# A graph network's weighing stage: plain scatter into a table ordered by destination block, read back and summed by one-hot products

## The edit

`weigh` no longer merges rows nor adds them in DRAM. Every slot has a row of its own in one table, `dst_rows_dram`, of 132 words (528 bytes): 128 values and the last four fields of the slot's record, the last of them minus the destination's number within its block of 128 nodes. The table is ordered by part of the slots (groups 0 to 93, 94 to 147, 148 to 181, 182 to 207) and within a part by destination block, padded to 54, 34, 26 and 20 sets of 8 tiles: 134 in all. Once a part's rows have landed, SyncE loads its sets, ScalarE turns the destination numbers into one-hots as relu(1 - (n + dl)^2), TensorE forms the products with the rows, transposed, and VectorE adds them to the block's columns in `vals`. The first part's sets begin at group 96.

The places in the table are counted in three stages: `place_and_project` counts edges by part and block (one more small product a tile), `load_records` turns the counts into starts, and `score` ranks each slot within its block by a running table in PSUM (`ranks_of`, `own_rank`, `dst_slot`). The table is zeroed while placing runs: 94 pieces instead of 20, about 72 MB (137216 rows of 528 bytes) instead of 12.8 MB. `middle` takes the sums from `vals` without loads, additions or transposes. Several buffers move into `vals` and the unused third of `tab`.

```diff
+BOUNDS = (0, 94, 148, 182, NT // G)
+DG = (54, 34, 26, 20)
+DT = 2 * G
+W = F + 4
@@ place_and_project
-                for acc in c.acc_dram:
-                    ...
+                with sp.Fori(0, NW - 2) as i:
+                    ...
+                    for j in range(2):
+                        sp.dma_start(pieces[:, bass.ds((2 * i + j) * PIECE, PIECE)], c.fill[:, :]).then_inc(c.s_azero, 16)
+                    dve.tensor_tensor(ohd[:, b], ..., ALU.is_equal).then_inc(s_dblk, 1)
+                    dve.tensor_tensor(part[:, b], ..., ALU.is_ge).then_inc(s_part, 1)
+                    for k in range(PG):
+                        ins = pe.matmul(psp[0:PARTS, 0:NW], part[:, b, k, :], ohd[:, b, k, :], ...)
@@ score
+                def blocks(g, r):
+                    dve.tensor_scalar(step_of[:, r % 2, :], c.delta[:, :], c.seltab[:, bass.ds(g, 1)], None, ALU.mult)
+                    dve.tensor_tensor(ohd[:, r % 2], ..., ALU.is_equal).then_inc(s_dblk, 1)
+                def own_rank(g, r):
+                    dve.wait_ge(s_rank, g + 1)
+                    dve.tensor_tensor(ranks[:, :, :], run, ohd[:, r % 2], ALU.mult).then_inc(s_own_slot, 1)
+                def dst_slot(g, r):
+                    dve.tensor_reduce(c.didx[:, bass.ds(g * SG, SG)], ranks[:, :, :], AX_X, ALU.add).then_inc(s_slot, 1)
+                def ranks_of(g, r):
+                    ...
+                    pe.matmul(run, onep[:, :], step_of[:, b, :].unsqueeze(1).to_broadcast([PARTS, SG, WC]), ...)
+                    for k in range(SG - 1):
+                        pe.matmul(run[:, k + 1:SG, :], c.ones[:, :], ohd[:, b, k, :]...to_broadcast([P, SG - 1 - k, WC]), ...)
+                    pe.matmul(run, c.tri[:, :], ohd[:, b], ...).then_inc(s_rank, 1)
@@ weigh, SyncE
+                for j in range(PARTS):
+                    for r in range(RING):
+                        sp.wait_ge(s_sent[r], 16 * G * len(range(r, BOUNDS[j + 1], RING)))
+                    for d in range(DOFF[j], DOFF[j + 1]):
+                        wait_count(sp, s_dsum, 2 * (d - RING + 1))
+                        sp.dma_start(drows[:, d % RING, :, :],
+                                     c.d_dram[d * DT * P:(d + 1) * DT * P, :].rearrange("(t p) w -> p t w", p=P)
+                                     ).then_inc(s_din[d % RING], 16)
@@ weigh, GpSimd
-                    pool.wait_ge(s_out, g + 1)
                     pool.wait_ge(s_idx, g + 1)
+                    pool.wait_ge(s_lane, g + 1)
+                    pool.wait_ge(s_con, g + 1)
                     for k in range(G):
-                        wait_count(pool, s_sent[k], 16 * g)
-                        pool.indirect_dma_start(c.acc_dram[k][:, :], ...idx[:, r, k:k + 1]...,
-                                                rows[:, r, k, 0:F], None, compute_op=ALU.add).then_inc(s_sent[k], 16)
+                        pool.indirect_dma_start(c.d_dram[:, :], ...idx[:, r, k:k + 1]...,
+                                                rows[:, r, k, :], None).then_inc(s_sent[r], 16)
@@ weigh, VectorE: alike, test, choose, index and the two destination copies are gone
                 def weighed(g, r):
+                    dve.tensor_copy(idx[:, r, :], c.didx[:, bass.ds(g * G, G)]).then_inc(s_idx, 1)
+                def add(d, r):
+                    win = load_windows(dve, c, c.dve_regs, "dst", 2 * d, 2)
+                    for k in range(DT):
+                        if k % G == 0:
+                            dve.wait_ge(s_dsum, 2 * d + k // G + 1)
+                        dve.wait_ge(s_dadd, DT * d + k + 1)
+                        acc = c.vals[:, bass.ds(win[k] * P, P)]
+                        dve.tensor_tensor(acc, acc, psd[r % 2][:, k * P:(k + 1) * P], ALU.add).then_inc(s_dadd, 1)
@@ weigh, ScalarE: the copy of the merged rows is gone
+                def lanes(g, r):
+                    act.activation(rows[:, r, :, F:W], c.rec[:, bass.ds(g * G, G), R - (W - F):R], ACT.Copy).then_inc(s_lane, 1)
+                def lane_onehots(d, r):
+                    act.wait_ge(s_din[r], (d - r) * (16 // RING) + 16)
+                    for h in range(2):
+                        wait_count(act, s_doh, 2 * d + h - 1)
+                        for k in range(G):
+                            ins = act.activation(dsq[:, h, k * P:(k + 1) * P], c.iota[:, :], ACT.Square,
+                                                 bias=drows[:, r, h * G + k, DL:DL + 1])
+                        ins.then_inc(s_dsq, 1)
+                    for h in range(2):
+                        act.wait_ge(s_dsq, 2 * d + h + 1)
+                        wait_count(act, s_dsum, 2 * d + h - 1)
+                        act.activation(doh[h][:, :], dsq[:, h, :], ACT.Relu, bias=1.0, scale=-1.0).then_inc(s_doh, 1)
@@ weigh, TensorE: rows_of and merge are gone
+                def block_sums(d, r):
+                    b = r % 2
+                    for h in range(2):
+                        pe.wait_ge(s_doh, 2 * d + h + 1)
+                        wait_count(pe, s_dadd, DT * (d - 2) + G * (h + 1) + 1)
+                        for k in range(G):
+                            ins = pe.matmul(psd[b][:, (h * G + k) * P:(h * G + k + 1) * P], drows[:, r, h * G + k, 0:F],
+                                            doh[h][:, k * P:(k + 1) * P], start=True, stop=True)
+                        ins.then_inc(s_dsum, 1)
@@ middle
-                    works(step, (0, residual), (2, sums), (0, attribute(0)), ...
+                    works(step, (0, residual), (0, attribute(0)), ...
-                    works(step, (1, project), (-1, halves), (2, turn), (0, turn_rows))
+                    works(step, (1, project), (-1, halves), (0, turn_rows))
```

More of the change, by code:

```diff
@@ L46 @@
 R = 16
-C_ATTR, C_DST, C_SL, C_ID = 8, 10, 11, 12
+C_ATTR, C_DST, C_SL, C_ID, C_DB, C_DL = 8, 10, 11, 12, 13, 14
 WC = NW + 1
@@ L52 @@
 LINE = CT * P
-ACC = 4
-AROWS = NP + P
-ZC = 10
+BOUNDS = (0, 94, 148, 182, NT // G)
+PARTS = len(BOUNDS) - 1
+LAG = 2
+D0 = BOUNDS[1] + LAG
+DG = (54, 34, 26, 20)
+DOFF = tuple(sum(DG[:j]) for j in range(PARTS + 1))
+DT = 2 * G
+TRASH = DOFF[PARTS] * DT * P
+W = F + 4
+DL = F + C_DL - (R - (W - F))
+PAD_ROWS = SLOTS - E + P
+PIECE = -(-TRASH * W // (P * 2 * (NW - 2)))
 BIG = float(2 ** 100)
 EPS = 1e-5
-MARK = 1.1
 PG = 8
@@ L134, in _ @@
                                    pattern=[[1, P]], channel_multiplier=-1)
[L136 to L140, removed]
+                pool.affine_select(out=c.after[:, :], in_=c.after[:, :], compare_op=ALU.is_gt, fill=0.0, base=1,
+                                   pattern=[[-1, P]], channel_multiplier=1)
+                pool.tensor_copy(c.iotaw[:, :], ii[:, 0:WC])
 SIDES = ("src", "dst")
@@ L420, in _ @@
                 load(0)
-                for acc in c.acc_dram:
-                    rows = acc.rearrange("(p r) f -> p (r f)", p=P)
-                    for j in range(AROWS // P // ZC):
-                        sp.dma_start(rows[:, j * ZC * F:(j + 1) * ZC * F], c.fill[:, :]).then_inc(c.s_azero, 16)
+                pieces = c.d_dram.rearrange("r w -> (r w)")[0:P * 2 * (NW - 2) * PIECE].rearrange("(p x) -> p x", p=P)
                 with sp.Fori(0, NW - 2) as i:
@@ L500, in finish @@
                                              op0=ALU.mult, op1=ALU.add).then_inc(s_idx, 1)
+                    wait_count(dve, s_part, g)
+                    dve.scalar_tensor_tensor(out=pos[:, :], in0=chunk[:, :], scalar=-float(NT - 1), in1=tile[:, :],
+                                             op0=ALU.mult, op1=ALU.add).then_inc(s_pos, 1)
+                    dve.wait_ge(s_pos, g + 1)
+                    dve.tensor_tensor(part[:, b], pos[:, :].unsqueeze(2).to_broadcast([P, PG, PARTS]),
+                                      thr[:, :].unsqueeze(1).to_broadcast([P, PG, PARTS]), ALU.is_ge).then_inc(s_part, 1)
                 def step(i, b):
@@ new lines, in _ @@
+                dve.memset(onef[:, :], 1.0).then_inc(s_mat, 1)
+                step(dve.tensor_scalar(first[:, :], eye[:, 1:2], float(DOFF[1] * DT * P), None, ALU.mult))
+                for j in range(2, PARTS):
+                    step(dve.scalar_tensor_tensor(out=first[:, :], in0=eye[:, j:j + 1], scalar=float(DOFF[j] * DT * P),
+                                                  in1=first[:, :], op0=ALU.mult, op1=ALU.add))
+                dve.tensor_scalar(c.delta[:, NW:WC], eye[:, 0:1], float(TRASH), None, ALU.mult).then_inc(s_mat, 1)
@@ new lines, in _ @@
+                dve.wait_ge(s_mat, 5)
+                dve.wait_ge(s_btio, 4)
+                for j in range(PARTS):
+                    dve.tensor_copy(c.seltab[:, BOUNDS[j] // 2:BOUNDS[j] // 2 + 1], eye[:, j:j + 1])
+                dve.wait_ge(s_bmm, 1)
+                step(dve.tensor_copy(cnt[:, :], ps_b[0:PARTS, 0:NW]))
+                step(dve.tensor_scalar(cnti[:, :], cnt[:, :], float(P - 1), None, ALU.add))
+                step(dve.tensor_scalar(tili[:, :], cnti[:, :], 7, None, ALU.arith_shift_right))
@@ L720, in _ @@
```

(93 more changed lines are left out.)

296 lines of the change are left out of this document (191 added, 105 removed).

## The program it belongs to

```python
scores = jnp.sum(q[src] * k[dest], axis=-1) / jnp.sqrt(jnp.float32(D)) + attention_mask
seg_max = jax.ops.segment_max(scores, src, num_segments=N)
ex = jnp.exp(scores - seg_max[src])
weights = ex / jax.ops.segment_sum(ex, src, num_segments=N)[src]
weighted = v[src] * weights[:, :, None]                      # E x 8 x 16
out = jax.ops.segment_sum(weighted, dest, num_segments=N)    # the sum by destination
x = _layernorm(x + out.reshape(N, F) @ Wo.T + bo)
# second layer: h = silu([x[row], x[col], edge_attr] @ eW1 + eb1), silu(h @ eW2 + eb2),
# summed by row, and a node network and a layer norm on the sums
```

## Baseline

| | |
|---|---|
| median of 3 runs | 5489.18 us (5486.84 to 5490.83) |
| span of the profiled execution | 5485.4 us |
| GpSimd busy | 4120.0 us (75%) |
| TensorE busy, matmul | 2866.4 us (52%) |
| VectorE busy | 2423.9 us (44%) |
| ScalarE busy | 779.2 us (14%) |
| written by the core in all | 93.92 MB |
| read by the core in all | 198.74 MB |

### Profiler output for the unedited kernel

How to read it: one execution, slowest core, us unless ns; L and a number is a source line. 1 busy time by engine, 2 the same in 40 slices (tenths; PEclk the granted TensorE clock), 3 DMA queues, 4 the chain that set the end, 5 groups by cost and what they waited for, 6 DMA issues and landing times. The chain is left out here.

```text
span 5485.4 us, 85482 instructions
## 1 busy us (share of the span) xinstructions
PE 2866.4 (52%) x21791; PEld 2562.0 (47%) x21792; DVE 2423.9 (44%) x6521; ACT 779.2 (14%) x1649; POOL 4120.0 (75%) x5002
## 2 busy tenths in 40 slices
PE   6444444442333333331565666666653577778776
PEld 5333333331333333331455555555553466677765
DVE  7655555552333333336533333333333644444445
ACT  0111111110000000000111111111111322222222
POOL 1688888886888888883588888888886377777773
PEclk9666666665555555555787778787786799999999
DMA  2300000001222222220243444444445433333333
GB/s 85 110 11 11 10 11 11 11 10 68 72 72 71 69 72 70 70 71 21 24 35 35 35 35 35 35 35 35 35 35 94 120 78 77 77 78 76 78 76 82
DMA packets 301449, 293.46 MB, mean 53 GB/s; under 512 B 62976, under 2 KB 240570, under 8 KB 300377
## 3 DMA queue, kind: packets, MB, share of 16 engines
q0 software_dynamic: 201376, 176.66, 20.7%
q1 hardware_dynamic: 100024, 116.22, 7.2%
HBM read 198.74 MB, written 93.92 MB: 53 GB/s over the span
## 5 line engine op out<-in xcount | busy, mean ns | idle before, releaser
L1106 POOL DMA_INDIRECT sums_dram<-we_merged_rows,we_idx x832 | 1289.7, 1550 | 385.3 <-issue 204.6
L1685 POOL DMA_INDIRECT ed_bg<-b_rows_dram,ed_idx x832 | 808.7, 972 | 262.5 <-issue 240.7
L800 POOL DMA_INDIRECT sc_k<-k_rows_dram,sc_idx x832 | 827.1, 994 | 145.3 <-POOL sc_idx L789 130.4
L640 POOL DMA_INDIRECT records_dram<-rec_out,row_idx x784 | 779.2, 994 | 207.9 <-POOL rec_out L627 164.4
L900 PE MATMUL ps_q<-tab,sc_oht 128*128 x1664 | 386.5, 426 | 740.8 <-DVE sc_oht L813 740.8
L900 PEld LDWEIGHTS ps_q<-tab,sc_oht 128*128 128x128 f32 x1664 | 358.8, 327 | 772.3 <-issue 772.3
L1257 PE MATMUL ps_merged<-we_rows,we_same_dst 128*128 128x129 f32 x1664 | 337.7, 366 | 585.2 <-issue 428.9
L1257 PEld LDWEIGHTS ps_merged<-we_rows,we_same_dst 128*128 128x128 f32 x1664 | 288.9, 261 | 620.9 <-issue 611.4
L1159 DVE SCALAR_TENSOR_TENSOR we_firsts<-we_merged_rows,lane_unmark,two_marks 128x4 f32<-128x4 f32 x208 | 46.3, 222 | 1012.6 <-ACT we_merged_rows L1202 1012.6
L828 DVE TENSOR_TENSOR sc_prods<-ps_q,sc_k 128x1024 f32<-128x1024 f32 x104 | 127.3, 1224 | 745.3 <-DMA sc_k<-k_rows_dram,sc_idx 745.3
L1719 DVE TENSOR_TENSOR vals<-vals,ps_ed_s 128x128 f32 x832 | 238.9, 287 | 391.8 <-PE ps_ed_s L1816 296.7
(11 more groups left out here) (307 smaller groups left out, 6534.6 us busy)
## 6 DMA issues: line engine op xcount, KB each, us to landing
sc_lane_rows<-lanes_dram SPq DMA_DIRECT2D x104, 256.0 KB, 3.4
ed_lane_rows<-lanes_dram SPq DMA_DIRECT2D x104, 256.0 KB
sc_k<-k_rows_dram,sc_idx POOLq DMA_INDIRECT x832, 2.5
sums_dram<-we_merged_rows,we_idx POOLq DMA_INDIRECT x832, 3.3
ed_bg<-b_rows_dram,ed_idx POOLq DMA_INDIRECT x832
sums_dram<-zero_rows SPq DMA_DIRECT2D x20, 640.0 KB, 8.7
records_dram<-rec_out,row_idx POOLq DMA_INDIRECT x784
mi_rows<-sums_dram SPq DMA_DIRECT2D x48, 256.0 KB, 4.5
```

What stands on the lines that cost most here:

```text
L640: pool.indirect_dma_start(c.rec_rows, bass.IndirectOffsetOnAxis(ap=idx[:, b, j:j + 1], axis=0), out[:, b, j, :], None, bounds_check=SLOTS ...
L800: pool.indirect_dma_start(kg[:, r, k * F:(k + 1) * F], None, c.k_dram[:, :], bass.IndirectOffsetOnAxis(ap=idx[:, r, k, C_DST:C_DST + 1], a ...
L1106: pool.indirect_dma_start(c.acc_dram[k][:, :], bass.IndirectOffsetOnAxis(ap=idx[:, r, k:k + 1], axis=0), rows[:, r, k, 0:F], None, compute ...
L1685: pool.indirect_dma_start(bg[:, r, k * F:(k + 1) * F], None, c.b_dram[:, :], bass.IndirectOffsetOnAxis(ap=idx[:, r, k:k + 1], axis=0)).the ...
```

## On the chip

The kernel now needs 4.0% less time.

| | before | after |
|---|---|---|
| median | 5488.54 us (5486.84 to 5490.83, 4 runs) | 5266.44 us (5258.7 to 5273.76, 4 runs) |
| ratio | | 0.9597, 95% interval 0.9583 to 0.961 |
| profiled span | 5485.4 us | 5269.8 us |
| first to last scatter of the weighing | 1541.1 us | 1221.7 us |
| last scatter to first gather of the edge stage | 160.0 us | 235.2 us |

The kernel is 4% faster; the forecast was 5060 us, range 4980 to 5190. The span fell by 215.6 us: -319.4 in the scattering, +75.2 between it and the edge stage, +26.8 ahead of it, +1.8 in the edge stage and the end.

What follows compares the result with a forecast made beforehand. The prediction took GpSimd's accumulating scatters to bound the weighing stage, 1541 us at 7.4 us a group. It summed 5489 - 440 (weighing) - 20 (middle stage) + 30 (new work) to about 5060 us, range 4980 to 5190.

Steps and rivals of the forecast that it cites:

- the addition sets the pace: Weighing stage: GpSimd's accumulating scatters set the pace, 1541 us; without the addition the stage takes about 1100 us, 440 less.
- The old period: Weighing before the change: 7.4 us a group, four scatters of 1.55 us, the rest waits for landed sums and an index.
- The first 96 groups: Weighing, groups without block work: plain transfers holding GpSimd 0.994 us each, about 4.2 us a group, 403 us.
- The 112 block groups: Weighing, groups also carrying a read-back tile set: 5.4 us each because ScalarE's clamps wait for TensorE, 605 us.
- The uncovered end: Weighing, last part after every scatter has landed: 20 or so steps without cover at about 3.7 us, 90 us.
- The middle stage: Middle stage: bound by VectorE, 38.3 us busy of 40; without the addition of four tables gives up about 20 us.
- 30 us of new work ahead and around: New table arithmetic ahead of scoring and the end of the large zeroing: together about 30 us added, by estimate.
- the work inside the scoring loop: Placing and scoring loops: the extra work there should hide under GpSimd's transfers.
- The way to the other side: Weighing: reading 528-byte rows while scattering saturates transfers, 134 block steps at about 9 us, near 5520 us; chance of slower 0.03.

## Review

### Why the prediction missed: right in direction, short by 206 us

**Main cause of the gain.** The kernel is faster because a plain indirect scatter holds GpSimd for 0.97 us where the accumulating one held it for 1.55. With only the addition taken out of the scatters of the kernel before (the tables then hold last rows and not sums), the stage went from 1541 to 1056 us and the program from 5488.5 to 5003.2 us. That step of the forecast, that the addition sets the pace and that taking it out frees the stage, held.

**What takes part of it back.** The block side, that is the read-back of the table, its one-hots, its products and its additions, costs 242 us: with all of it left out of the kernel after, the program took 5024.6 us instead of 5266.4. In the profiled runs, whose spans differ by 247 us, 164.5 us are in the scattering (1057.2 us from first to last scatter without it, 1221.7 with it) and 86 between the last scatter and the edge stage, which took 4 us less with it. Within the scattering the mechanism is a ring of waits between ScalarE and TensorE. TensorE stands idle for about 1.4 us a group until ScalarE has made the wide copy of the source one-hots, which stands behind ScalarE's clamps (the last step of the block one-hots), and these wait for TensorE's block products. The mean granted clock is 0.78 there, and in a turn read closely it is at 0.57 to 0.61 in the value products and 0.50 in the first half of the block products, so the products in the ring take longer. With the wide copy made one group earlier, ahead of the clamps, the clock was 0.97 and the program took 5116.7 us. With ten useless products a group put into the idle time and the ring left as it was, the clock was 0.99 and the program took 5138.5 us. So raising the clock alone gives back 128 of the 150 us; whether cutting the waits alone would do as much is not shown.

**Main cause of the shortfall against the forecast.** The forecast was 206 us too low. Two of its terms make up 214: a group of transfers was priced without the 0.30 us ahead of each transfer (81 us in the first 96 groups), and a group with block work was given about half a microsecond for the waits between ScalarE and TensorE where TensorE was idle 1.85 us (133 us in the other 112). Each of the other terms came within about 5 us.

Step by step:

- *The old period is the transfer's 1.55 us and waits for landed sums and for the index.* The second part did not hold. Every gap inside the old stage was at most 0.3 us, most of it put down to issue and not to a wait; this is the row ahead of the old scatter (us, cases):

```profile
  issue: 204.6, 672
```

  Another 45.0 us in 148 cases carry the name of a landing, with the same 0.30 us each. The 7.41 us a group are four times 1.55 and 0.30. The forecast took this time for waits that the change removes, and kept only some 0.2 us of it in a new group.
- *The first 96 groups at 4.2 us each, 403 us.* Measured 5.08 us, some 484 us from 2676.5 to about 3160, which is four times 0.967 and 0.30. The term was mis-sized by 81 us, by the gap of the step before. The gap is also why the stage took 1056 us with plain scatters in the kernel before and 1057 us in the kernel after without the block side.
- *The 112 block groups at 5.4 us, 605 us.* Measured 6.6 us, about 738 us (from 3160 to 3898). This is the step that failed by most, 133 us. The work itself was priced about right: TensorE 4.9 us a group (measured 4.77 at a mean clock of 0.78), ScalarE 4.0 (4.22). What failed is the wait: the forecast saw that the clamps wait for the products and added half a microsecond for it, but did not follow the ring to its end (clamp, wide copy, transposes, values, both halves of products, clamp), nor ask what TensorE's idle time in it would do to the clock. At a clock of 0.97 to 0.99 the groups took 5.13 to 5.26 us.
- *The uncovered end, 90 us.* The last scatter began at 3898.2 us and the last addition at 3993.3: 95 us. Held.
- *The middle stage gives up 20 us.* From the last sum to the first gather of the edge stage it went from about 157 us (4194 to 4351) to 140 (3993 to 4133): 17 us. Held, and VectorE, then 38.3 us busy of 40, is now at 31 to 33.
- *30 us of new work ahead and around.* Measured 26.8 us: the first gather of scoring began 8 us later, and scoring took 18 us more from its first to its last gather (1171.8 us instead of 1153.8). Held in size, but the forecast had said that the work inside the scoring loop would hide wholly under GpSimd, and 18 us of it did not. The index casts beside the gathers lengthened, first the kernel before, then after:

```profile
L789 POOL CAST sc_idx<-records 128x16 int32 (+1 forms) x832 | 181.0, 218 | 3.2
```
```profile
L926 POOL CAST sc_idx<-records 128x16 int32 (+1 forms) x832 | 192.6, 232 | 2.7
```

  That is 11.6 us more for 832 casts, and another 4 us in the gathers (827.1 to 831.2); that the denser VectorE slows them is not shown.
- *The way to the other side, saturated transfers, 9 us a block step and 5520 us in all.* It did not happen. With 130 of the 134 read-backs taken away the kernel took 5287.9 us, not less. ScalarE, which reads the loaded sets first, waited for a landing only 22.0 us in all, 3 times, at the starts of parts. The 5520 does not follow from the 9 us either: 134 steps of 9 us and the forecast's other terms add up to about 5570.

"TensorE: Matmul & The Clock Gate" of the Trainium skill, in its section on what is actually happening, gives two levels, 1.2 and 2.4 GHz, chosen by the engine's recent activity; the stretches here agree, 0.50 with TensorE busy 54% of the time and 0.99 with 75%, though inside a turn the level lags behind what the engine does. "Perfetto Trace Analysis" of the Trainium skill, in the section on a DMA instruction from GpSimd, says that the profiled interval is the making of descriptors and not the movement of data; this trace agrees as far as it shows, with 0.967 us on GpSimd and a median of 2.3 us to landing.

What stays open: why an accumulating scatter holds GpSimd longer; what the 0.30 us between transfers is; how much of the 150 us the waits alone are worth; and why TensorE got the lower level in the busiest part of each turn.

### What to carry to other kernels

Read a queue of short transfers by its period, not by the busy time of one: the 0.30 us of issue was in the trace of the kernel before and is worth 250 us over 832 transfers. Where two in-order engines feed each other, write the ring out from wait to wait, and look for a task that the other engine needs and that stands behind a wait for that same engine; moving one such copy gained 150 us. And where TensorE idles a little in each turn, look at its granted clock before its busy time, and inside the turn, not only as a mean: the same work took 4.77 us a group at a mean of 0.78 and 3.81 at 0.97.

### What was not expected of the hardware

- An accumulating indirect scatter of 128 rows of 512 bytes holds GpSimd for 1.550 us, a plain one for 0.958, in the same kernel at the same place.
- Idle stretches of TensorE of at most 1.5 us each, in a stage in which it was busy 72% of the time, went with a mean granted clock of 0.78; busy 75% with part of the gaps filled, 0.99. Inside a turn the clock was 1.00 while TensorE was idle and 0.50 to 0.61 in the value products and the first block products behind it. Adding 1340 useless products took 128 us off the program.
- Taking 130 transfers of 528 KB away made nothing faster, and the kernel 21 us slower.
